# A four-layer graph network: 448 + 66 columns in two preparations, packed low halves and a turned column sum in the second attention, and a reordered second preparation

### What is the reference?

```python
# layer 0: two signs of one attention, then one projection
h = inp @ W; Wh1 = h @ a[:F_out]; Wh2 = h @ a[F_out:]
e = leaky_relu(Wh1 + Wh2.T, 0.2)
...
# layer 1: eight heads of 64 columns
nX = a_ln * (nX - mean) / (std + EPS) + b_ln
kg = leaky_relu(at1 + at2.transpose(0, 2, 1), 0.2)
attention = softmax(where(mask, kg, NEG_FILL), axis=-1)
y = elu(attention @ nX + nX)
...
# layer 3: edge attention times a node attention
node_att = softmax(x @ node_w, axis=0)
e = (x @ edge_w) @ (x @ edge_w).T
output = (adj * node_att * softmax(where(adj > 0, e, NEG_BIG), axis=1)) @ (x @ weight) + bias
```

### What was edited?

Four things are joined. In `prep0` and `prep3` the product with 2 (or 1) narrow columns is no longer made by itself: the second (or first) 512 columns are parted into 448 and 64, and the narrow columns are appended to the 64 (`parted_product`), so that ACT and DVE evacuate more and smaller pieces. In `prep1` the loads of the later tiles of x, of w2 and of the vectors stand between the stores, and the stores are unrolled. At its end `prep1` also loads the first row of `u`, and copies of 20 rows of the masks and of `nv` are made by DMA to partitions 32 to 51 of the last source tile. In `attention1` the low half of `y` for the last source tile is packed by DMA into those partitions of the high half, so its second matmul goes; the column sum uses c as the stationary operand with one moving column, for two tiles at a time, and is turned back by one more matmul; in the first chunk ACT compares two tiles and DVE two.

```diff
+def parted_product(pe, wide, narrow, a_hi, a_lo, b_hi, b_lo, columns, rest):
+
+    for k in range(KC):
+        for i, (a, b) in enumerate(((a_hi, b_hi), (a_hi, b_lo), (a_lo, b_hi))):
+            ends = dict(start=(k == 0 and i == 0), stop=(k == KC - 1 and i == 2), skip_group_check=True)
+            pe.matmul(wide, a[:, k, :], b[:, k, columns], **ends)
+            last = pe.matmul(narrow, a[:, k, :], b[:, k, rest], **ends)
+    return last
...
                 def finish(t, b):
                     act.wait_ge(prod_done, done(t))
-                    act.activation(of_tile(z_hi, t), signs(b), ACT.Copy, scale=1 / WS).then_inc(z_hi_done, 1)
+                    for n, (to, of) in enumerate(pieces(z_hi, t, b)):
+                        if n == 2:
+                            act.wait_ge(uv_done, done(t))
+                        last = act.activation(to, of, ACT.Copy, scale=1 / WS)
+                    last.then_inc(z_hi_done, 1)
...
-                    for half in range(2):
-                        cols = slice(half * D, (half + 1) * D)
-                        if isinstance(t, int) and t == 0:
-                            pe.wait_ge(w_lo_made, half + 1)
-                        split_product(pe, main[:, b, cols], hT_hi[:, b], hT_lo[:, b], w_hi[:, half], w_lo[:, half], slice(0, D))
                     if isinstance(t, int) and t == 0:
+                        pe.wait_ge(w_lo_made, 1)
+                    split_product(pe, main[:, b, 0:D], hT_hi[:, b], hT_lo[:, b], w_hi[:, 0], w_lo[:, 0], slice(0, D))
+                    if isinstance(t, int) and t == 0:
+                        pe.wait_ge(w_lo_made, 2)
                         pe.wait_ge(wa_lo_made, 1)
-                    pe.wait_ge(uv_done, done(t - 1))
-                    last = split_product(pe, small[:, b, 0:2], hT_hi[:, b], hT_lo[:, b], wa_hi, wa_lo, slice(0, 2))
+                    last = parted_product(pe, main[:, b, D:D + CA], small[:, b, 0:DH + 2], hT_hi[:, b], hT_lo[:, b], wide_hi[:, 1], wide_lo[:, 1],
+                                          slice(0, CA), slice(CA, D + 2))
                     last.then_inc(prod_done, 1)
...
                 def low(t, b):
                     dve.wait_ge(z_hi_done, t + 1)
-                    dve.scalar_tensor_tensor(of_tile(z_lo, t), signs(b), 1 / WS, of_tile(z_hi, t),
-                                             ALU.mult, ALU.subtract).then_inc(z_lo_done, 1)
+                    for (to, of), (high, _) in zip(pieces(z_lo, t, b), pieces(z_hi, t, b)):
+                        last = dve.scalar_tensor_tensor(to, of, 1 / WS, high, ALU.mult, ALU.subtract)
+                    last.then_inc(z_lo_done, 1)
...
-                for n_c, (t0, n) in enumerate(CH):
+                def load_x(n_c):
+                    t0, n = CH[n_c]
                     if t0 + n == T:
                         sp.wait_ge(x1_out, 16 * IB)
                     sp.dma_start(x_all[:, t0:t0 + n, :], x_t[:, t0:t0 + n, :]).then_inc(x_in[n_c], 16)
-                sp.dma_start(valid[:], dram["valid"]).then_inc(v_in, 16)
-                sp.dma_start(keep["aln"][:], dram["aln"].broadcast_to([P, DH])).then_inc(ln_in, 16)
-                sp.dma_start(keep["bln"][:], dram["bln"].broadcast_to([P, DH])).then_inc(ln_in, 16)
...
-                def store(t, b):
+
+                def store(t):
                     sp.wait_ge(c_made, done(t))
-                    sp.dma_start(dram["c1"].rearrange("(t p) d -> t p d", p=P)[ds(t, 1)].rearrange("o p d -> p (o d)"),
-                                 c_out[:, b, :]).then_inc(c_stored[b], 16)
-
-                loop_tiles(sp, store)
+                    sp.dma_start(dram["c1"].rearrange("(t p) d -> t p d", p=P)[t], c_out[:, t % 2, :]).then_inc(c_stored[t % 2], 16)
+
+                for n_c in range(3):
+                    load_x(n_c)
+                for t in range(T):
+                    store(t)
+                    if t == 0:
+                        load_x(3)
+                    if t == 2:
+                        load_x(4)
+                    if t == 4:
+                        sp.dma_start(w2[:], dram["w2"].rearrange("(k p) n -> p k n", p=P)).then_inc(w2_in, 16)
+                    if t == 6:
+                        sp.wait_ge(iso_copied, 1)
+                        sp.dma_start(dram["isos"], isoT[0:T, :].bitcast(F16)).then_inc(iso_out, 16)
+                    if t == 8:
+                        sp.dma_start(valid[:], dram["valid"]).then_inc(v_in, 16)
+                        sp.dma_start(keep["aln"][:], dram["aln"].broadcast_to([P, DH])).then_inc(ln_in, 16)
+                        sp.dma_start(keep["bln"][:], dram["bln"].broadcast_to([P, DH])).then_inc(ln_in, 16)
                 for stored in c_stored:
                     sp.wait_ge(stored, 16 * (T // 2 + 1))
                 sp.wait_ge(at_in, 16 * IB)
                 sp.wait_ge(iso_out, 16)
-                sp.dma_start(at8[ISO:ISO + 1, T - 1, :], dram["isos"].rearrange("(o t) c -> o (t c)", o=1)).then_inc(iso_in, 16)
+                for row in (ISO_LOW, ISO):
+                    sp.dma_start(at8[row:row + 1, T - 1, :], dram["isos"].rearrange("(o t) c -> o (t c)", o=1)).then_inc(iso_in, 16)
+                sp.dma_start(at8[32:32 + LAST, T - 1, :], dram["at8"][0:LAST, T - 1, :]).then_inc(iso_in, 16)
                 sp.wait_ge(w2_lo_made, KC)
                 for i, part in enumerate((w2_hi, w2_lo)):
                     sp.dma_start(dram["w2s"][i], part[:]).then_inc(w2_out, 16)
+                sp.wait_ge(nv_made, 1)
+                sp.dma_start(nv[32:32 + LAST, :, T - 1:T], nv[0:LAST, :, T - 1:T], allow_slow_non_contiguous=True).then_inc(nv_packed, 16)
                 sp.wait_ge(upt_copied, 1)
                 for n in range(2):
                     sp.dma_start(dram["rows1"][n * 4 * T:(n + 1) * 4 * T, :], upT[0:4 * T, n, :]).then_inc(rows_out, 16)
                 sp.wait_ge(rows_out, 32)
+                sp.dma_start(keep["u"][:, 0], dram["rows1"].rearrange("(k t) p -> k (t p)", k=H)[0:1, 0:T // 2 * P].broadcast_to([P, T // 2 * P])).then_inc(
+                    keep["u_in"][0], 16)
                 sp.wait_ge(w2_out, 32)
-                sp.wait_ge(iso_in, 16)
+                sp.wait_ge(iso_in, 48)
+                sp.wait_ge(nv_packed, 16)
 
...
                 act.wait_ge(e_need, 1)
+                act.wait_ge(nv_packed, 16)
                 for n, (to, of, by) in enumerate(((d1, nv, -1.0), (d2, nv, -0.2), (f2, t2, -0.8))):
...
         OWN = {1: (6,), 4: (18,)}
-        own = lambda ch: OWN.get(ch, ())
+        own = lambda q: (0, 1) if q == 0 else OWN.get(q % NC, ())
...
-                for g in range(RU):
-                    load_u(g)
+                load_u(1)
                 for k in (1, 2):
                     load_c(k)
+                pack_y(0)
                 for g in range(ALL):
                     k, n = divmod(g, NB)
...
+                    if n == 1 and k + 1 < H:
+                        pack_y(k + 1)
                     if g + RU < ALL:
                         sp.wait_ge(b_ready, (g + 1) * NC)
                         load_u(g + RU)
...
                     for j in range(j0, j0 + nj):
-                        if j in own(ch):
+                        if j in own(q):
                             continue
                         last = act.activation(above[:, q % RA, j - j0], u[:, g % RU], ACT.Relu, bias=nvs[:, g // NB, j:j + 1],
                                               scale=STEEP, saturate=False)
-                        if (g, j) == (0, 1):
-                            split(0, 0, 0)
                     last.then_inc(above_made, 1)
...
                 act.wait_ge(set_up, 1)
+                split(0, 0, 0)
                 for g in range(ALL):
                     k, n = divmod(g, NB)
                     act.wait_ge(u_in[g % RU], 16 * (g // RU + 1))
...
                     dve.tensor_tensor(y[k % 2][:, of, n, 1], yf[:, of, :], y[k % 2][:, of, n, 0], ALU.subtract).then_inc(ylo_made, 1)
 
-                def mean_row(k):
+                def copy_column(k):
 
                     dve.wait_ge(column_made, k + 1)
                     if k > 0:
+                        dve.wait_ge(column_turned, k)
+                    dve.tensor_copy(spread[:, ISO_LOW:P:ISO - ISO_LOW], column[:, k % 2, DH:DH + 1].broadcast_to([P, 2])).then_inc(column_copied, 1)
+
+                def mean_row(k):
+
+                    dve.wait_ge(column_turned, k + 1)
+                    if k > 0:
                         dve.wait_ge(row_made, 3 * k)
-                    dve.tensor_scalar(vrow[ISO:ISO + 1, :], column[ISO:ISO + 1, k % 2, 0:DH], YS / N, YS, ALU.mult, ALU.add).then_inc(row_made, 1)
+                    dve.tensor_scalar(vrow[ISO_LOW:P, :], column[ISO_LOW:P, k % 2, 0:DH], YS / N, YS, ALU.mult, ALU.add).then_inc(row_made, 1)
...
@@ -1707,11 +1768,8 @@
                 normalise(0, 0)
                 weigh(0, 0, 0)
                 dve.tensor_tensor(f2[:], f2[:], iso[:].unsqueeze(1).broadcast_to([P, H, T]), ALU.max)
```

(98 more changed lines are left out.)

54 lines of the change are left out of this document (30 added, 24 removed).

### Where does the old version spend its time?

How to read it: one execution, slowest core, us unless ns; L and a number is a source line. 1 busy time by engine, 2 the same in 40 slices (tenths; PEclk the granted TensorE clock), 3 DMA queues, 4 the chain that set the end, 5 groups by cost and what they waited for, 6 DMA issues and landing times. The chain is left out here.

```text
span 2451.9 us, 70198 instructions
## 1 busy us (share of the span) xinstructions
PE 2285.0 (93%) x29752; PEld 1488.8 (61%) x29752; DVE 1709.8 (70%) x2954; ACT 1568.0 (64%) x2557; POOL 34.8 (1%) x43
## 2 busy tenths in 40 slices
PE   7979999999999686999999968799979999999999
PEld 4535555555555356999999963355557545555554
DVE  5747888888887577899999975832366334556674
ACT  3438888888888477899998967522246344444452
POOL 1210000000000000000000000000000000000000
PEclk9989999999999897999999989999989999999999
DMA  4022222232222542111112225011111233434441
GB/s 174 9 72 72 83 83 83 83 95 100 83 83 85 195 175 64 34 51 51 49 42 51 61 63 185 13 36 36 36 49 62 83 98 113 121 100 121 117 133 36
DMA packets 223870, 201.00 MB, mean 82 GB/s; under 512 B 148392, under 2 KB 181326, under 8 KB 219363
## 3 DMA queue, kind: packets, MB, share of 16 engines
q1 hardware_dynamic: 222002, 189.01, 25.4%
q10 hardware_dynamic: 1584, 7.93, 0.9%
HBM read 145.31 MB, written 51.46 MB: 80 GB/s over the span
## 5 line engine op out<-in xcount | busy, mean ns | idle before, releaser
L1419 ACT ACTIVATE m_above<-m_u,m_nvs 128x1408 fp8e5<-128x1408 f32 x320 | 438.4, 1454 | 7.1 <-DMA m_u<-rows 7.1
L951 PE MATMUL m_acc<-keep_z_hi,m_p_hi 128*128 128x448 f16 x968 | 338.3, 354 | 21.2 <-DVE m_p_lo L835 18.3
L951 PE MATMUL m_acc<-keep_z_hi,m_p_lo 128*128 128x448 f16 x924 | 326.4, 353 | 0.0
L951 PE MATMUL m_acc<-keep_z_lo,m_p_hi 128*128 128x448 f16 x924 | 325.0, 352 | 0.0
L1747 PE MATMUL m_acc<-right_x_all,m_b 128*128 128x64 f16 x3872 | 241.8, 194 | 21.0 <-DVE m_b L1477 18.5
L1747 PE MATMUL m_acc<-right_x_all,m_c 128*128 128x64 f16 x3872 | 241.2, 193 | 7.9 <-issue 4.1
L1747 PEld LDWEIGHTS m_acc<-right_x_all,m_b 128*128 128x128 fp8e5 x3872 | 233.0, 99 | 20.0 <-DVE m_b L1477 19.3
L1749 PE MATMUL m_acc<-right_x_all,m_b 128*128 128x64 f16 x3872 | 241.8, 194 | 0.6 <-issue 0.4
L1749 PE MATMUL m_acc<-right_x_all,m_c 128*128 128x64 f16 x3872 | 241.1, 193 | 0.6 <-issue 0.3
L1747 PEld LDWEIGHTS m_acc<-right_x_all,m_c 128*128 128x128 fp8e5 x3872 | 231.1, 98 | 9.1 <-DVE m_c L1485 4.6
L1749 PEld LDWEIGHTS m_acc<-right_x_all,m_b 128*128 128x128 fp8e5 x3872 | 232.3, 98 | 2.6 <-issue 2.5
(11 more groups left out here) (389 smaller groups left out, 5729.7 us busy)
## 6 DMA issues: line engine op xcount, KB each, us to landing
m_at<-adjT SPq DMA_DIRECT2D x11, 1408.0 KB, 7.1
m_at<-adjT SPq DMA_DIRECT2D x11, 1280.0 KB
m_u<-rows SPq DMA_DIRECT2D x16, 704.0 KB, 4.4
low<-m_lw SPq DMA_DIRECT2D x32, 256.0 KB, 5.0
at<-edge_at SPq DMA_DIRECT2D x22, 352.0 KB, 3.3
keep_at<-at ACTq DMA_DIRECT2D x11, 704.0 KB, 5.7
keep_at_first<-at SPq DMA_DIRECT2D x22, 352.0 KB, 3.4
p_x_all<-x SPq DMA_DIRECT2D x4, 1536.0 KB, 12.1
```

Source lines behind the costliest of these rows:

```text
L951: return pe.matmul(acc[:, n % 3, s, of], part(m, q, s, low), z[:, m % T, s, of], start=first, stop=last, skip_group_check=True)
L1419: last = act.activation(above[:, q % RA, j - j0], u[:, g % RU], ACT.Relu, bias=nvs[:, g // NB, j:j + 1], scale=STEEP, saturate=False)
```

### How long did it take before?

| | before |
|---|---|
| median of 3 runs | 2453.43 us (2449.72 to 2460.1) |
| profiled execution | 2453.71 us, span 2451.9 us |
| mean granted TensorE clock | 0.972 |
| PE busy | 2285.0 us (93%) |
| DVE busy | 1709.8 us (70%) |
| ACT busy | 1568.0 us (64%) |
| prep0, by the trace | about 20 to 160 us |
| prep1, by the trace | about 822 to 924 us |
| attention1, by the trace | about 925 to 1452 us |
| prep3, by the trace | about 1790 to 1930 us |

### Did it help?

Change in run time: -0.97%.

| | before | after |
|---|---|---|
| median | 2453.64 us (2449.72 to 2460.1, 4 runs) | 2431.28 us (2428.78 to 2432.6, 4 runs) |
| profiled execution: span | 2451.9 us | 2426.9 us |
| ratio | | 0.9903 (95% interval 0.989 to 0.9917) |

The kernel is 22 us faster, inside the range of 2403 to 2441 us. That is 10 us less of a gain than the 32 us that were forecast (2421 us). The profile after shows PE at 2252.2 us busy (93%), DVE at 1715.3 (71%), ACT at 1569.4 (65%).

What follows compares the result with a forecast made beforehand. The prediction took TensorE to bound nearly all stretches that the change touches. Its terms were 10 (outer preparations) + 14 (second attention) + 5 (second preparation) + 3 (first chunk) = 32 us, to 2421 us, range 2403 to 2441.

Steps and rivals of the forecast that it cites:

- The second attention's body: Second attention: one of 44 matmuls dropped (10 us) and a cheaper column sum (14 us); 14 of the 24 us counted.
- The term for the dropped products: Second attention: dropping one of 44 64-column matmuls removes 352 at 0.029 us each, 10 us.
- The column sum: Second attention: eleven matmuls with few moving columns and a turn replace 22 fp32 matmuls, saving 1.7 us per head, 14 in all.
- the 0.22 us: New column sum: price of one matmul with few moving columns, 7.0 / 32 us; eleven cost 2.4 us.
- The old sum: Second attention: a window's 545 other matmuls take 15.75 us, so the old column sum's 22 fp32 matmuls cost 4.25 us.
- the share: Second attention: 14 of 24 us counted, because DVE (19.85 of 20) and ACT (20.00) are as full as PE.
- The two outer preparations: The two preparations with narrow matmuls: 6 us saved in each, less a little for longer evacuations; 10 us for both.
- The price per tile: Outer preparations: wide plus narrow matmul 0.24 us, a 448 + 65 pair 0.217; 0.022 us saved, twelve times per tile.
- the 2 us for what is taken back: Outer preparations: longer evacuations by ACT and DVE take a little back from 6 us in each, leaving 10 for both.
- The second preparation: PE waited 7.3 us for ACT's squares, behind c_out's stores queued behind x and w2; earlier stores should return 5 us.
- The start of the second attention: First chunk: two fewer compares (1.4 us each), u wait 1 us shorter, less 1 for delayed exponentials; 3 us counted.
- The rival: Second attention: packing and turned sum stall PE some 4 us x 8, ACT and DVE cancel the rest; near 2466 us; no separate chance.

### Why was the prediction right, and where its terms were not?

**The outcome.** The time fell by 22 us (ratio 0.9903, 0.989 to 0.9917). The forecast was 32 us less, 2421 us with a range of 2403 to 2441. Direction and range held. The traces differ by 25.0 us, and of these the places that the forecast priced gave 19 (4.4 + 5.2 + 4.6 + 4.7) where it had 32. The other 6 us came at places that it had no term for, and that part of the gain is luck; 19 us alone would have been inside the range too.

**The main cause.** Three places of like size gave 14.5 of the 25 us: the second preparation 4.6 us, the start of the second attention 4.7, and the body of the second attention 5.2. In the second preparation the products took 81.8 us instead of 86.4, since the first stores of c no longer stand behind the late loads. With the old order of transfers put back alone they took 85.5 us, and PE's wait for ACT's squares was 6.8 us again, after 3.8 (the kernel took 2433.14 us, ratio 0.9927); in five more kernels with the new order they took 80.9 to 82.6 us. At the start of the attention the first mask came 5.7 us after the stage's first instruction instead of 12.2; this is read from the traces (5.7 to 5.8 us in six more kernels that keep this edit), and no run undoes it. In the body PE was freed of 27 us of matmuls, of which 5 to 8 us show: with both cuts undone the kernel took 2440.99 us (ratio 0.9937, 0.9922 to 0.9951), 8 us more than the changed kernel by the ratios, give or take 5.

**The second attention's body, forecast 14 us, found 5 (trace) to 8 (run).** The term for the dropped products was right: 352 matmuls of 0.029 us, 10 us. The column sum was to save 1.7 us a head, and saved 2.1. Its prices were right in part by luck. The row of 32 small fp32 matmuls behind the 0.22 us shows 16 matmuls twice, so one of them took 0.44 us, and it ran before the granted clock first rose (at 26.3 us; wide matmuls started every 0.43 us up to there and every 0.22 us from there on). At full clock one of the new ones takes 0.24 us. The old sum was put at 4.25 us and takes 5.1: its 22 matmuls are 44 of the 567 records of the 20 us window that was read, so 523 others, not 545, share that window. And 4.25 less 2.4 is 1.85, from which a turn can't make 2.2, a figure that the sum doesn't use.

The step that failed is the share: 14 of 24 us were to count although DVE and ACT were taken to be as full as PE. In the changed kernel the half-heads repeat a pattern of 30.98 and 32.23 us, 63.2 us a head, to a hundredth of a microsecond. In four of seven heads the kernel before was already in that pattern, so there nothing was to be had. In the other three it stood above by 3.7, 0.7 and 2.3 us, and that is what came back, less 1.3 us in the first half-head, into which work was moved. A mean busy share could not tell this, and the one that was read was the fuller of two windows: DVE was busy for 19.85 of 20 us in it, and for 16.07 in the one before it. The list of periods could, and it was in the trace of before. But it is a list of one execution: with both cuts undone six of seven heads stood above the pattern, and the time from the first mask of the second half-head to that of the sixteenth was 449.4 us, 13.5 more than in the changed kernel. So 5 to 8 us is what the two kernels and the medians show, and the size is not known better. The opposite reading, that PE has slack everywhere, is wrong as well: with 37 us of matmuls added to the changed kernel it took 2458.48 us, 27 us more (31 by the ratios).

**What holds the pattern.** In one half-head of each pair ACT waits 4.6 us for DVE's product of the next head, and DVE then waits 2.8 us for ACT's masks. Taking most of ACT's wait away by making the split later left the same time between masks at 436.5 us, against 435.9 (the kernel took 2425.16 us, ratio 0.9891, not told from the changed kernel): DVE then waited 16.7 us for PE's sums. There each of the three engines is busy for 95 or 96% of the stretch, and that order only names another one. Whether some order gets below 436 us wasn't tried.

**The two outer preparations, forecast 10 us, found 2.4 + 2.0.** The price per tile was right: tiles that nothing disturbs are 5.96 us apart before and 5.73 after in the first preparation, 6.05 and 5.77 in `prep3`, where 0.26 had been worked out. What failed is the 2 us for what is taken back. PE waited 1.4 us for low halves in the first preparation, and in `prep3` that wait went from 1.5 to 3.9 us; these follow from the smaller pieces. Another 0.8 us in the first preparation does not: its first result came at 31.54 us instead of 30.70 because the granted clock rose at 28.6 us instead of 26.3. In the runs with the same code where it rose at 26.3 to 26.7 us, that result came at 30.43 to 30.60 us. Some 1.5 us of `prep3` stay open.

**The second preparation, forecast 5 us, found 4.6**, and its mechanism was the one named.

**The start of the second attention, forecast 3 us, found 4.7.** Between the stage's first instruction and the first mask 6.5 us were gained, where 4 had been put down. Two compares fewer were priced rightly (2.8 forecast, 2.6 found). The wait for u was to shrink by 1 us and ACT starts 2.3 us earlier. And 1.6 us more came from an edit that the forecast left out, the halves of the second part of `y`, which now are made behind the first mask. Against this, 1.8 us were lost at the end of the preparation, where 1 was forecast; 1.4 of those are in one place, told below.

**The rival**, that the packing transfers and the turned sum stall PE at the last chunk of each head, did not come about: no wait for them shows.

**Not forecast:** 2.8 us between the end of the first preparation's tiles and `attention0`. About 1.7 us of that is the granted clock in a short run of 24 matmuls (5.4 us long after, 7.0 before). It is the luck of one execution. Six more kernels were traced, each the changed one with one or two things altered elsewhere; with the same code here, five of them took 7.0 us for these 24 matmuls, and one took 5.4. The rest, about 1.1 us, goes with a small transfer: from the issue that writes a row to the one that reads it back 2.6 us pass instead of 3.9, in the changed kernel and in all six altered ones. Why is not shown. From the first matmul of `attention0` to the second preparation 1.4 us were gained, and behind `prep3` 2.2. Neither part was changed. The six altered kernels took 644.3 to 644.9 us for the first (645.4 before, 644.0 after) and 518.6 to 520.8 us for the second (521.0 before, 518.7 after).

### What carries over to other kernels?

Before counting a cut of the busiest engine in a stage where three engines are nearly full, list the periods of the loop one by one. Where they repeat to a hundredth of a microsecond, as in four of seven heads here, relieving that engine gained nothing; what came back was what stood above the pattern. Do this for more than one execution: how many heads stand above it differed from trace to trace. Price what a cut takes back as carefully as what it takes away; here the per-tile prices were right to 0.04 us and more than half of the sum still went. Count the matmuls in the code before dividing a row's time by its number of records: each fp32 matmul stands there twice. The cheapest microseconds were at the joints of the stages: a load issued one stage earlier, work that the first mask doesn't need put behind it, and stores that don't queue behind loads nobody needs yet.

### What did the runs show of the hardware?

**The clock falls behind the new column sum.** Behind five of the seven new column sums between the first mask of the second half-head and that of the sixteenth, the granted clock went to 0.50 for 3.4 us. Here is one of them, in windows of the changed kernel; the sum runs from 1142.4 to 1145.0 us:

```profile
core 0: us, PE busy (x) PEld busy (x) DVE busy (x) ACT busy (x) POOL busy (x), PEclk, DMA share, GB/s
1142.00:1144.00 2.00, 2.00 (x34) 2.00 (x30) 0.27 (x1) 2.00 (x3) 0.00 (x0) 1.00 0.75 287
1144.00:1146.00 2.00, 2.00 (x31) 2.00 (x31) 0.92 (x1) 2.00 (x2) 0.00 (x0) 0.70 0.18 73
1146.00:1148.00 2.00, 2.00 (x42) 2.00 (x40) 2.00 (x2) 2.00 (x3) 0.00 (x0) 0.50 0.04 8
1148.00:1150.00 2.00, 2.00 (x70) 2.00 (x68) 2.00 (x3) 2.00 (x3) 0.00 (x0) 0.95 0.00 0
```

Over that stretch, the time lost to it (a piece's length times one minus its granted clock, summed) is 8.5 us in the changed kernel and 6.8 with the old order of transfers, but 1.7 before, 1.7 with the old column sum alone and 0.0 with both cuts undone. PE was busy all the while by the records; before the fall it had run fp32 matmuls of one column. A pair of the 64-column matmuls took 107 ns in it, and 58 to 59 ns right before and after. The new sum differs from the old one in three things: it has one moving column, it loads c as its weights, and it stands in the other half-head. No run shows which of them brings the clock down. The new sum saves 2.1 us a head, 14.7 in the seven of the stretch, and gives almost half of it back in the clock, 6.8 us more lost than before. The Trainium skill says in "TensorE: Matmul & The Clock Gate", Part 1, that a clock gate on PE stands at half or full rate by how busy PE has been recently. The trace agrees on the levels (0.50 and 1.00, 1.2 and 2.4 GHz; values between are windows that hold both); that PE can be busy without a gap in the records and still lose the clock is what the rows add.

**A table load moved behind a wait.** ACT loads the table for the exponentials in 1.28 us. Before, this ran at 915.62, in ACT's idle time, and the exponentials started at 922.03 as soon as their input came. With one wait more in front of them (for the packing of `nv`), the load came behind it: it started at 911.07 after 6.62 us of idling, and DVE waited 2.33 us for the exponentials instead of 0.95. The Trainium skill says in "ScalarE: Activation LUTs", "Step-by-step: what each stage is for", that the compiler places the load right before the activation. The trace agrees in both kernels as to the order; on which side of a wait it falls is seen only in the trace.

**PE pauses that name no cause** ("issue" in the view of waits) came to 7.2 us before and to 12.4 in the run with both cuts undone, from the first mask of the second half-head to that of the sixteenth, with the same matmuls in both. All PE waits that the view lists came to 10.1 and 12.4 us there, and the times themselves are 442.5 and 449.4 us. What the pauses are, and how much of the 6.9 us is theirs, stays open.
